# A graph-network kernel on one core: the context products of layer-1 units moved one projection back

## The edit

In the layer-1 units 2, 4, ..., 28 (14 of them; `late` is true for units 1 and 30, and unit 31 has an order of its own) `contexts_after` is 2. There TensorE issues contexts 0 to 3 behind projections 1, 2, 3 and 4; before, they stood behind projections 0, 1, 2 and 3. ScalarE's copies `c_copy` and VectorE's statistics of the contexts move one place back with them, and the aggregation, the layer-norm scalars and the first two normalisations stand behind `n_low(4)` and `n_low(5)`. The other units keep their order. No instruction is added or left out.

```diff
+        def contexts_after(k):
+
+            return 2 if k and not late(k) and layer_of(k) == 1 else 1
+
...
-                projection(0)
-                if before:
-                    context(0)
-                if late(k):
-                    values(3)
-                projection(1)
-                if before:
-                    context(1)
...
-                projection(4)
-                projection(5)
+                for o in range(6):
+                    projection(o)
+                    q = o + 1 - contexts_after(k)
+                    if before and 0 <= q < G:
+                        context(q)
+                    if late(k) and o == 0:
+                        values(3)
+                    if h_between and o < KC:
+                        transposes(o)
...
-                if before:
+                if before and contexts_after(k) == 1:
                     c_copy(0)
                 if late(k):
                     v_high(3)
...
+                for o in range(1, 4):
+                    n_high(o)
+                    if before:
+                        c_copy(o + 1 - contexts_after(k))
+                    if not late(k):
+                        h_next(o - 1)
                 if not late(k):
...
                     h_high_last()
                 if before and late(k):
                     normalize(2)
                 n_high(4)
+                if before and contexts_after(k) == 2:
+                    c_copy(3)
...
+                if contexts_after(k) == 2:
+                    n_low(0)
+                    if final is not None:
+                        residual(2, final)
+                    n_low(1)
+                    stats(0)
+                    if final is not None:
+                        residual(3, final)
+                        final_scalars(final)
+                    h_split(0)
+                    n_low(2)
+                    stats(1)
+                    h_split(1)
+                    n_low(3)
+                    stats(2)
+                    h_split(2)
+                    if final is not None:
+                        final_apply(0, final)
+                    n_low(4)
+                    stats(3)
+                    aggregate()
+                    if final is not None:
+                        final_apply(1, final)
+                    n_low(5)
+                    layernorm_scalars()
+                    normalize(0)
+                    normalize(1)
+                    v_bias(3)
+                    if final is not None:
+                        final_apply(2, final)
+                        final_apply(3, final)
+                    return
                 n_low(0)
```

More of the change, by code:

```diff
@@ L469, in step @@
                 values(2)
-                projection(0)
-                if before:
-                    context(0)
-                if late(k):
-                    values(3)
-                projection(1)
-                if before:
-                    context(1)
-                if h_between:
-                    transposes(0)
-                projection(2)
-                if before:
[L482 to L489, removed]
-                projection(4)
-                projection(5)
+                for o in range(6):
[7 more added lines that the diff above has]
+                        transposes(o)
                 if not late(k):
@@ L650, in step @@
                     v_high(3)
-                n_high(1)
-                if before:
-                    c_copy(1)
-                if not late(k):
[L655 to L665, removed]
+                for o in range(1, 4):
[4 more added lines that the diff above has]
+                        h_next(o - 1)
+                if not late(k):
                     h_high_last()
```

## The computation

```python
for l in range(2):
    m_left  = einsum('bsh,oh->bso', h, W_left[l])          # the "projections" n
    m_right = einsum('bsh,oh->bso', h, W_right[l])
    u_left  = einsum('bih,bjh->bij', h, m_left)  / sqrt(H) # the "scores" u
    u_right = einsum('bih,bjh->bij', h, m_right) / sqrt(H)
    u = u_left * triu(adj, 0) + u_right * transpose(triu(adj, 1))
    e = exp(u) * adj
    attention = e / (sum(e, axis=2) + 1e-10)
    v = einsum('bsh,oh->bso', h, W_lin[l]) + b_lin[l]      # the "values" v
    ctx = matmul(attention, v)                             # the "context" c
    h = relu((ctx - mean) / (std + 1e-3) * ln_a[l] + ln_b[l])
out = layernorm(x + h)
```

## Baseline

| what | before |
|---|---|
| time, median of 3 runs | 876.26 us (876.06 to 876.56) |
| the profiled execution | 875.26 us, its span 873.4 us |
| PE busy | 845.4 us, 97% of the span |
| DVE busy | 656.0 us, 75% |
| ACT busy | 411.9 us, 47% |
| POOL busy | 392.4 us, 45% |
| share of the chain that ended last | PE 84%, DVE 9%, ACT 4%, issue 2% |

### Its profile

The page is one execution under the profiler, slowest core; times in us unless marked ns, Lnnn a source line. Parts: engine busy times, 40 slices in busy tenths (PEclk is TensorE's granted clock), DMA queues, the critical chain, the costliest instruction groups (busy, mean ns, idle before and its releaser), DMA issues.

```text
span 873.4 us, 13318 instructions
## 1 busy us (share of the span) xinstructions
PE 845.4 (97%) x4660; PEld 755.8 (87%) x4660; DVE 656.0 (75%) x1405; ACT 411.9 (47%) x764; POOL 392.4 (45%) x409
## 2 busy tenths in 40 slices
PE   8999999999999999999999999999999999999980
PEld 7998889898898998889898898998889898899870
DVE  5675776778867687776778867687776778857677
ACT  5554544445544445544445544445544455543540
POOL 2432453633536444453633536444453633536244
PEclk9999999999999999999999999999999999999995
DMA  8801013031220403013031220403013030210101
GB/s 242 198 13 37 14 48 85 13 110 25 66 56 13 121 13 110 14 48 85 14 109 25 67 55 13 121 13 110 14 48 85 13 109 13 69 53 2 37 0 72
DMA packets 94945, 51.31 MB, mean 59 GB/s; under 512 B 67232, under 2 KB 94752, under 8 KB 94880
## 3 DMA queue, kind: packets, MB, share of 16 engines
q1 hardware_dynamic: 94880, 50.48, 21.6%
HBM read 37.88 MB, written 12.58 MB: 58 GB/s over the span
## 4 chain that ended last, share of the span: by engine, by line
PE 84%; DVE 9%; ACT 4%; issue 2%; POOL 0%; POOLq 0%; DVEq 0%
PE ps_n L326 13%; PE ps_n L328 13%; PE ps_n L327 13%; PE ps_v L326 7%; PE ps_v L328 7%; PE ps_v L327 7%; PE ps_u L326 5%; PE ps_u L328 5%; PE ps_u L327 5%; PE ps_c L326 3%; PE ps_c L328 2%; PE ps_c L327 2%; DVE c_sb L780 2%; PE ps_t L431 2%; DVE shift L766 2%
## 5 line engine op out<-in xcount | busy, mean ns | idle before, releaser
L1031 POOL TENSOR_TENSOR v_lo<-vb,v_hi 128x384 fp32r<-128x384 f32 x128 | 128.9, 1008 | 152.4 <-ACT v_hi L548 152.3
L560 ACT ACTIVATE n_hi<-ps_n 128x512 fp32r<-128x512 f32 x192 | 114.5, 596 | 171.3 <-PE ps_n L328 171.1
L740 DVE TENSOR_TENSOR n_lo<-ps_n,n_hi 128x512 fp32r<-128x512 f32 x192 | 131.9, 687 | 84.0 <-ACT n_hi L560 82.4
L1042 POOL TENSOR_TENSOR std<-mv,half 128x4 f32<-128x4 f32 x32 | 39.2, 1224 | 203.1 <-DVE mv L755 203.1
L326 PE MATMUL ps_v<-wlinT_hi,hT_hi 128*128 128x384 f32 x384 | 129.1, 336 | 0.3 <-DVE vb L734 0.2
L328 PE MATMUL ps_v<-wlinT_hi,hT_lo 128*128 128x384 f32 x384 | 128.8, 335 | 0.0
L327 PE MATMUL ps_v<-wlinT_lo,hT_hi 128*128 128x384 f32 x384 | 128.6, 335 | 0.0
L734 DVE TENSOR_TENSOR vb<-ps_v,b_bc 128x384 f32<-128x384 f32 x128 | 71.0, 555 | 76.1 <-PE ps_v L328 61.0
L326 PE MATMUL ps_n<-hT_hi,wL_hi 128*128 128x512 f32 x288 | 116.5, 404 | 0.3 <-DVE wL_lo L696 0.3
L548 ACT ACTIVATE v_hi<-vb 128x384 fp32r<-128x384 f32 x128 | 66.3, 519 | 103.2 <-DVE vb L734 101.9
L326 PE MATMUL ps_n<-hT_hi,wR_hi 128*128 128x512 f32 x288 | 113.8, 395 | 0.0
(11 more groups left out here) (116 smaller groups left out, 1745.8 us busy)
## 6 DMA issues: line engine op xcount, KB each, us to landing
x_in<-in_x_dram SPq DMA_DIRECT2D x60, 192.0 KB, 3.8
out_dram<-y_out SPq DMA_DIRECT2D x15, 768.0 KB, 3.6
x_res<-in_x_dram SPq DMA_DIRECT2D x14, 768.0 KB, 4.4
adjT<-in_adj_dram SPq DMA_DIRECT2D x64, 64.0 KB, 2.3
adj_in<-in_adj_dram SPq DMA_DIRECT2D x16, 256.0 KB, 2.8
x_in<-in_x_dram SPq DMA_DIRECT2D x3, 768.0 KB, 4.4
c_sb<-in_L_gnn_W_left_dram SPq DMA_DIRECT2D x2, 576.0 KB, 6.8
y_out<-in_L_gnn_W_right_dram SPq DMA_DIRECT2D x2, 576.0 KB, 8.5
```

What stands on the lines that cost most here:

```text
L560: nc.scalar.activation(n_hi[:, ch, :, side, :], ps_n[o % 2][:, :].rearrange("p (q i) -> p q i", q=G), ACT.Copy).then_inc(act_nhi, 1)
L740: nc.vector.tensor_tensor(n_lo[:, ch, :, side, :], ps_n[o % 2][:, :].rearrange("p (q i) -> p q i", q=G), n_hi[:, ch, :, side, :].bitcast(F32),
L1031: nc.gpsimd.tensor_tensor(v_lo[n % 2][:, q, 0:H], vb[:, q % 2, :], v_hi[n % 2][:, q, 0:H].bitcast(F32), ALU.subtract)\
L1042: nc.gpsimd.tensor_tensor(std[:, :], mv[:, :, 1], half[:, :], ALU.pow)\
```

## Forecast, written ahead of the run

TensorE, 97% busy, bounds the kernel; projection 2 to 5 gains a context (0.53 us), loses a 0.22 us wait; with the new wait, 0.05 to 0.12 us later in each of 14 units, about +1.2: 877.4 us, range 874.6 to 879.8.

## On the chip

New time over old: 1.0603, so slower.

The kernel after takes 928.75 us (median of 4 runs, 928.27 to 929.06) against 876.16 us before (4 runs, 875.85 to 876.56): ratio 1.0603, 95% interval 1.0591 to 1.0616. It is 6% slower. The profiled span went from 873.4 to 926.6 us at the same granted clock of TensorE (0.987 and 0.988 of full speed), so the loss of 53.2 us is no matter of the clock.

The account below looks back on a forecast made before the run.

Parts of the forecast that it names:

- The old waits: TensorE in layer-1 units: idles before contexts 0 and 1 (10.1 us in all) and projection 4 (0.22 us) all vanish.
- The new wait before projection 2: TensorE, layer-1 units: ready near 436.35 us, it idles until about 437.06 for the low part of projection 0.
- hand-over and restart: Between VectorE's low part of projection 0 ending (436.91 us) and TensorE's projection 2 starting: an estimated 0.15 us.
- VectorE's chain to the low part of projection 2: Layer-1 units: VectorE reaches this low part about 0.5 us earlier, with one statistics instruction fewer ahead of it.
- the risk on the slow side: Projection 4 has some 0.1 us of slack against VectorE; a miss of 0.2 us a unit would give 880 us.
- The chain behind it: VectorE's statistics, aggregation, scalars and normalising end later, but still ahead of the next unit's masked scores, adding nothing.
- The strongest way to the other side: ScalarE's first high part comes some 0.3 us earlier, shrinking the new wait; 14 x 0.3 us come off, 873.2 us.

## Afterwards

### Why the prediction was wrong

I forecast 877.4 us with a range of 874.6 to 879.8 and gave a chance of 0.50 to a time within 0.2% of before; the time was 928.75 us, against 876.16 before. The main cause of the 52.6 us is not in the part of the change that I priced: I priced the layer-1 units alone and put the layer-0 units at nothing, and 46.8 us of the loss arose there, where TensorE's transposes were moved ahead of the ScalarE step that frees their bank.

**What I overlooked: the transposes.** The rewritten TensorE loop also moves the three groups of transposes of the layer-0 units one projection earlier. Before, they stood behind projections 1, 2 and 3; in the loop, `transposes(o)` stands behind projection `o`, so behind 0, 1 and 2. I took the other units to keep their order, and the description of the change says so; that is wrong. ScalarE's order was kept in those units: it makes `h_full` of piece `c`, which frees the one bank `ps_t` for the next group, only behind the high part (`n_hi`) of projection `c+1`. Before, the next group of transposes came a whole projection later. Now transposes 1 and 2 are reached right behind that projection and its context, and three steps of ScalarE must first end: the high part (0.60 us), the context's copy (0.49 us) and `h_full` (0.77 us), in the traced unit from 433.56 to 435.24 us, of which TensorE's own context fills only the first 0.3. The trace after has 28 such waits, 35.0 us with nothing on TensorE and 44.0 us by its weight loads, where before there was none. A layer-0 unit takes 30.12 us instead of 26.78, and 14 x 3.34 = 46.8 us; besides the two waits this holds a longer wait of the scores for the last low part, 9.1 us in all instead of 3.6. Runs show it from both sides: with the transposes moved alone in the kernel before it took 922.9 us (875.8 without), and with the transposes put back alone in the changed kernel 882.0. With the transposes left early but ScalarE's pieces moved one place earlier as well it took 886.0 us: the place against ScalarE's order makes 42.8 us, the early place itself 4.0. This could have been read from the diff without the trace: where a change rewrites a list of calls as a loop, write out the new list for each kind of unit.

That ScalarE's piece can't overtake the high part that stands ahead of it shows in the rows of both engines. By the Trainium skill, Perfetto Trace Analysis, section "Tensor Engine Instruction (MATMUL, LD_WEIGHTS)", ScalarE, VectorE and GpSimd take their instructions strictly first in, first out, and only TensorE may pull a weight load ahead; the trace agrees: the high part at 433.56 us, idle for 2.03 us before it, is followed by the copy at 434.08 and the piece at 434.47, though transposes 0, its input, were over by 430.84 + 0.60 = 431.44.

**The old waits go.** I said that the waits before contexts 0 and 1 and before projection 4 vanish. The first two did: 10.1 us in 27 waits became one of 0.4 us. The third did not: 0.22 us at the weight load became 0.35. The waits also stood in 13 layer-1 units and not in the 14 that I multiplied by; unit 2 had none of the three, before or after.

**The new wait before projection 2.** I said that projection 2 would now wait for the low part (`n_lo`) of projection 0, some 0.7 us (436.35 to 437.06), and be under way 437.06 - 431.70 = 5.36 us behind the start of projection 0. The trace has a wait of 0.75 us at the weight load, and the start at 463.59 - 458.34 = 5.25 us, plus 0.1 us for a first matmul that lasts 0.50 instead of 0.39 us. My estimate of 0.15 us for hand-over and restart was 0.06 (463.53 to 463.59) and 0.1. This step held, and so did what lay under it: the low part ends 5.19 us behind the start of projection 0 and did so at 5.21 before.

**The term that was mis-sized: VectorE's chain to the low part of projection 2.** I let it come 0.5 us earlier, as one statistics instruction fewer stands ahead, and left 0.1 us of slack before projection 4. It came 0.12 us earlier: it ends 10.68 us behind the start of projection 0 and did so at 10.80 before. The order puts the residual of context 2 in the statistics' old place, while GpSimd makes its last `v_lo`; there it takes 0.91 instead of 0.55 us. The slack was gone, and projection 4 waits and restarts. The stretch from the start of projection 2 to that of projection 5, which I had at 7.71 us, took 471.82 - 463.59 = 8.23, and the stretch from projection 0 to 5 grew by 0.47 us instead of about 0.1, which makes 6.1 us in 13 units. That is the 6.2 us which the late contexts cost alone (882.0 us with the transposes put back, 875.8 before). With the transposes put back and the residual one place later the kernel took 878.3 us; with the transposes put back and the low part ahead of the split of the next input (`h_split`) it took 877.8 us. Both are some 2 us above the 876.0 us of before, where I had forecast about 1.2: without the late low part, the late contexts come out near my forecast for them, a trade of old waits for one about as long. The prediction had named this slack as the risk on the slow side (880 us); it was the outcome of that part. Unit 2, which has the late contexts and no residuals, lost nothing (25.05 and 25.06 us).

**The chain behind it.** I said that VectorE's later statistics, scalars and normalisations add nothing. They didn't: from projection 5 to the next unit a layer-1 unit took 457.33 - 444.71 = 12.62 us before and 484.45 - 471.82 = 12.63 after.

**The strongest way to the other side**, an earlier high part on ScalarE, didn't come about: it starts 3.89 us behind projection 0 (462.23) and did so at 3.91 (435.61).

### What to carry to other kernels

Before pricing a move, write out each engine's list of calls before and after, for every kind of unit, also those that the change isn't said to touch; a loop in place of a list can shift one of its calls. A consumer moved earlier can lose much unless the producer that frees its buffer moves earlier in its own engine's order: here ScalarE's order turned the early transposes into two stands of TensorE of 1.3 us per unit (even with ScalarE's order moved along, nothing was gained: 886.0 us against 882.0 with the transposes left where they were). And where the slack is 0.1 us, the 0.55 us that a VectorE instruction takes in its old place isn't good enough: see what GpSimd does at the new place.

### What the hardware showed that was not expected

A VectorE instruction with two inputs in SBUF (`c_sb` and `x_res`, 384 columns) takes 0.55 us alone. Begun at 463.45 us, while GpSimd's `v_lo` ran from 462.94 to 463.94, it took 0.91 us and ended 0.42 us behind GpSimd's. Moved to 0.1 us behind GpSimd's end, in another run, it took 0.55 us again. In the kernel with the low part of projection 2 ahead of the split, where the residual still lies in the overlap, it took 0.91 us too. VectorE's low parts, with one input in PSUM and one in SBUF, took 1.29 us for two, unstretched, in the same overlap, and GpSimd's own instruction took 1.00 and 1.02 us in the two cases. Where the residual comes first it is GpSimd that is late: a residual begun at 460.31 us took its 0.55, and GpSimd's product with the adjacency (`ex`), begun at 460.41, took 1.05 us, while the same instruction beside a VectorE instruction that reads PSUM (428.43 us) took 0.74. By the Trainium skill, GPSIMD Engine Reference, section "1. Specifications", GpSimd's SBUF interfaces are shared with VectorE and contend with instructions of VectorE that have two SBUF inputs; these rows agree, in which instruction is stretched and in which isn't.
